# Preparing the second layer in twenty slices, dealing the big product's matmuls singly, and narrowing the stages for the sequence's ends

## What was changed

- `PREPS` goes from 7 to 20. The same preparation work is cut into smaller slices that are spread over the pairs 2 to 21, with the functions split accordingly (`prep_squares` / `prep_kernels`, `prep_scales` / `prep_roots` / `prep_tables`, `prep_mst` / `prep_m13`, `prep_w1`, `prep_m4`, and so on). On TensorE most slices move to the end of a pair.
- The big product is numbered matmul by matmul (`ffn(ly, j, lo, hi)`) and cut at any of them, in the old order. Between the stages v-u, u-t, t-conv, conv-turn and after turn the first layer had 9, 12, 12, 6 and 9 of its 48 matmuls and has 8, 11, 14, 6 and 9; the second layer had 18, 18, 15, 9 and 12 of its 72 and has 13, 17, 20, 10 and 12 (three more for the ranks in both).
- `ends_2` makes 6 x 64 columns in place of 512 and `ends_3` 5 x 64 in place of 512, by TensorE and in the VectorE operations that follow.
- The second layer's first pair is loaded before the first layer's last store but one, and split on GpSimd and ScalarE inside the first layer's last pair; its second pair is loaded earlier too.

```diff
-PREP, PREPS = 2, 7
+PREP, PREPS = 2, 20
...
+        def slide(t, at, by, step, n):
+            one = t[:, :, :, at:at + step * (n - 1) + 1:step]
+            return bass.AP(one.tensor, one.offset, [list(one.ap[0]), [one.ap[1][0] + by, 2]] + [list(d) for d in one.ap[2:]])
...
# GpSimd, last pair (ScalarE's x_next likewise)
                     if not last:
                         x_next(j)
+                    elif not ly["lora"]:
+                        neighbours(0, layers[1])
+                        split_low(0, layers[1])
...
# VectorE, one slice per pair
                 if i == 0:
                     prep_squares(ly, link)
                 elif i == 1:
                     prep_turned(ly, link)
+                    prep_kernels(ly, (0,))
+                elif i == 2:
+                    prep_kernels(ly, (1, 2, 3))
+                elif i == 3:
                     prep_styles(ly, link)
-                elif i == 2:
-                    prep_scales(ly, link)
-                elif i == 3:
+                elif i == 4:
+                    prep_scales(ly)
+                    prep_pack()
+                elif i == 5:
+                    prep_chosen(link)
+                elif i == 6:
+                    prep_roots(ly, link)
+                elif i == 7:
+                    prep_tables(ly, link)
+                elif i == 8:
                     prep_blur_t(ly, link)
+                elif i == 9:
                     prep_blur_n(ly, link)
                     prep_w3(ly, link)
+                elif i == 10:
                     prep_down(ly, link)
...
+                elif i == 18:
+                    prep_b_rows(link, 0)
+                elif i == 19:
+                    prep_b_rows(link, 1)
+                    prep_base(link)
...
+            def ffn(ly, j, lo, hi):
+                s = ly["s"]
+                for i in range(lo, hi):
+                    e, k = ffn_place(ly, i)
+                    part = i % 3
+                    if not k and not part:
+                        if not e:
+                            pe.wait_ge(s["ct_ready"], 4 * j + 2)
+                        pe.wait_ge(s["ffn_out"], block_outs(ly, j, e))
+                    if k == CHUNKS - 2 and not e and not part:
+                        pe.wait_ge(s["ct_ready"], 4 * j + 4)
+                    cols, _ = block_cols(ly, e)
+                    last = mm(ffn_ps[e][:, 0:cols.stop - cols.start], ctf((ct_h, ct_h, ct_l)[part], k),
+                              (fw_h, fw_l, fw_h)[part][:, k, cols], start=not k and not part,
+                              stop=not ly["lora"] and k == CHUNKS - 1 and part == 2, skip_group_check=True)
...
                     for i, (q, sh) in enumerate(((1, 1), (0, 0), (1, 0), (0, -1))):
-                        last = mm(bank[4 + q][:, :], flat(m2[:, i, :, :]),
-                                  y8[:, :, :, 1 + sh:1 + sh + MH].rearrange("p e b m -> p (e b) m"),
+                        last = mm(bank[4 + q][:, 0:6 * NB], flat(m2[:, i, :, :]), slide(y8, 1 + sh, 1, 1, 3),
...
-                            last = mm(bank[2 + e][:, :], flat(m3[:, sh, :, :]), z16[:, e, :, sh:sh + 2 * MH],
+                            last = mm(bank[2 + e][:, 0:5 * NB], flat(m3[:, sh, :, :]), z16[:, e, :, 3 * e + sh:3 * e + sh + 5],
...
                 def body(j, step=None, composed=False):
                     if not composed:
                         stage_v(j)
-                    ffn_begin(ly, j - 1)
-                    ffn_chunk(ly, j - 1, 0)
-                    ffn_chunk(ly, j - 1, 1, (0,))
+                    ffn(ly, j - 1, 0, 8)
                     if not composed:
                         stage_u(j)
...
+                    ffn(ly, j - 1, 8, 19)
                     if not composed:
                         stage_t(j)
...
+                    ffn(ly, j - 1, 19, 33)
                     stage_conv(j, 0)
                     if step is not None:
                         prep_between(step)
                     stage_conv(j, 1)
...
+                    ffn(ly, j - 1, 33, 39)
                     stage_turn(j)
-                    ffn_end(ly, j - 1, True)
+                    ffn(ly, j - 1, 39, 48)
                     if step is not None:
                         prep_after(step)
...
                 def body_lora(j, composed=False):
...
+                    ffn(ly, j - 1, 0, 13)
...
+                    ffn(ly, j - 1, 13, 30)
...
+                    ffn(ly, j - 1, 30, 50)
                     stage_conv(j, 0)
                     stage_conv(j, 1)
                     turn_z(j - 1)
-                    ffn_row(ly, j - 1, 2, range(3, CHUNKS - 2))
+                    ffn(ly, j - 1, 50, 60)
                     stage_turn(j)
-                    ffn_end(ly, j - 1)
+                    ffn(ly, j - 1, 60, 72)
+                    ffn_ranks(j - 1)
```

More of the change, by code:

```diff
@@ L317, in _ @@
                     load_res(ly, j - 1)
+                if not n:
+                    sp.wait_ge(s["x_ready"], 2 * NPAIR)
+                    sp.wait_ge(s["stored"], stores(2))
+                    load_x(second, 0)
+                    sp.wait_ge(zs["bb_ready"], 1)
+                    for ec in range(2):
+                        load_f(second, ec)
                 sp.wait_ge(s["ffn_out"], ffn_outs(ly, NPAIR - 1))
@@ L321, in _ @@
                 if not n:
[L323 to L328, removed]
+                    sp.wait_ge(second["s"]["x_ready"], 2)
+                    load_x(second, 1)
                 sp.wait_ge(s["ffn_out"], ffn_outs(ly, NPAIR))
@@ L401, in _ @@
                                             ALU.subtract).then_inc(s["split_ready"], 1)
-                neighbours(0)
-                split_low(0)
+                if not ly["lora"]:
+                    neighbours(0)
+                    split_low(0)
                 x_next(0)
@@ L441, in prep_mst, with prep_m4 @@
                 last.then_inc(ly["s"]["w1_placed"], 1)
+            def prep_m4(ly, ps):
                 act.wait_ge(ly["s"]["blur_ready"], 1)
-                for p in range(2):
+                for p in ps:
                     for q in range(2):
@@ L468, in prep @@
                 ly = layers[1]
-                if i == 1:
+                if i == 3:
                     prep_late_loads(ly)
                     prep_wt(ly, 0)
-                elif i == 2:
+                elif i == 4:
                     prep_wt(ly, 1)
+                elif i == 5:
                     prep_sqrt(ly)
-                elif i == 3:
-                    prep_mst(ly)
-                elif i == 4:
+                elif i == 6:
+                    prep_m13(ly)
+                elif i == 7:
+                    prep_w1(ly)
+                elif i == 9:
+                    prep_m4(ly, (0,))
+                elif i == 10:
+                    prep_m4(ly, (1,))
+                elif i == 11:
                     prep_m2(ly)
-                elif i == 5:
+                elif i == 13:
                     prep_prior()
@@ L506, in _ @@
                     prep_sqrt(ly)
-                    prep_mst(ly)
+                    prep_m13(ly)
+                    prep_w1(ly)
+                    prep_m4(ly, (0, 1))
                 def fw_high(g0, g1):
@@ L514, in fw_high, with x_high @@
                         nc.scalar.copy(dst, bank[6 + g % 2][:, :].rearrange("p (k e) -> p k e", k=4)).then_inc(s["fw_hi"], 1)
-                def x_high(j, h, first=False):
-                    if not first:
-                        act.wait_ge(s["conv_acc"], 2 * j + h - 1)
+                def x_high(ly, j, h):
+                    s = ly["s"]
                     act.wait_ge(s["d_made"], 2 * j + h + 1)
@@ L522, in x_high, with x_next @@
                     nc.scalar.copy(d_h[h][:, :, 1:QL + 1], d_f[h][:, :, :]).then_inc(s["x_hi"], 1)
+                def x_next(j, h, last):
+                    act.wait_ge(s["conv_acc"], 2 * j + h + 1)
+                    if not last:
+                        x_high(ly, j + 1, h)
+                    elif not ly["lora"]:
+                        x_high(layers[1], 0, h)
                 def v_high(j):
@@ L592, in _ @@
                 w2_high(ly, 1)
-                x_high(0, 0, True)
-                x_high(0, 1, True)
+                if n == 0:
+                    x_high(ly, 0, 0)
+                    x_high(ly, 0, 1)
                 t_high(0)
@@ L612, in _ @@
                 w2_high(ly, 2)
-                x_high(1, 0)
-                x_high(1, 1)
+                x_next(0, 0, False)
+                x_next(0, 1, False)
                 fw_high(g + 4, g + 8)
@@ L677, in prep_squares, with prep_kernels @@
                                 wsq[:, :, :, :].rearrange("p l i k -> p (l i) k"), AX_X, ALU.add).then_inc(s["w2_ready"], 1)
-                for l in range(NL):
+            def prep_kernels(ly, ls):
+                for l in ls:
                     for g in range(2):
                         last = v.tensor_copy(wk[:, l, :, g, :], w_in[:, l, :, :].rearrange("p i k -> p k i"))
```

(135 more changed lines are left out.)

101 lines of the change are left out of this document (24 added, 77 removed).

## What the kernel has to compute

```python
def cond(x, style, weights, biases, mod_w, mod_b):
    out = x
    for i, typ in enumerate(('same', 'upsample', 'same', 'downsample')):
        s = style @ mod_w[i].T + mod_b[i]
        w = SCALE * weights[i] * s[:, None, :, None]
        w = w * rsqrt(sum(w * w, axis=(2, 3)) + EPS)[:, :, None, None]
        out = conv[typ](out, w) + biases[i]          # up and down also blur with (1, 3, 3, 1)
    return out

x = x + einsum('bsd,ed->bse', cond(x, cond_512, L0...), L0_ffn_identity)
h = cond(x, cond_512, L1...)
z = einsum('bth,erh->bter', h, A[active])
alpha = softmax(log(prior + 1e-12) + (h @ router_W.T + router_b)[active])
x = x + h @ W_base.T + b_base + sum_e alpha_e * (z_e @ B_e.T) * 2.0
```

## The kernel as it stood

| | |
|---|---|
| time, median of 3 runs | 1620.59 us (1616.82 to 1621.03) |
| profiled execution: time, span | 1616.13 us, 1614.3 us |
| mean granted TensorE clock | 0.979 of full speed |
| TensorE matmul busy | 1516.0 us (94%), 9655 matmuls |
| VectorE / ScalarE / GpSimd busy | 1045.2 us (65%) / 754.4 us (47%) / 466.3 us (29%) |
| chain that ended last: TensorE, VectorE | 81%, 13% |

### One profiled run, no edit

The page is one execution under the profiler, slowest core; times in us unless marked ns, Lnnn a source line. Parts: engine busy times, 40 slices in busy tenths (PEclk is TensorE's granted clock), DMA queues, the critical chain, the costliest instruction groups (busy, mean ns, idle before and its releaser), DMA issues.

```text
span 1614.3 us, 29276 instructions
## 1 busy us (share of the span) xinstructions
PE 1516.0 (94%) x9655; PEld 1394.1 (86%) x9655; DVE 1045.2 (65%) x2447; ACT 754.4 (47%) x1675; POOL 466.3 (29%) x537
## 2 busy tenths in 40 slices
PE   4888888899999999999988999999999999999998
PEld 4677777788888888888876999999999999999998
DVE  7745676555665565566566676677667766776674
ACT  3434353254544555554443454455445545554452
POOL 2213132132233333223321322332233223322330
PEclk9999998899999999999998999999999999999999
DMA  4251321233333333333233233233323332333221
GB/s 102 79 134 54 100 58 53 58 100 104 104 104 97 85 79 102 104 104 104 78 112 113 63 104 104 78 77 104 104 78 78 104 104 79 77 104 104 80 76 65
DMA packets 54336, 145.72 MB, mean 90 GB/s; under 512 B 17233, under 2 KB 19345, under 8 KB 54306
## 3 DMA queue, kind: packets, MB, share of 16 engines
q1 hardware_dynamic: 53616, 144.96, 33.1%
q10 hardware_dynamic: 690, 0.37, 0.1%
HBM read 111.75 MB, written 33.55 MB: 90 GB/s over the span
## 4 chain that ended last, share of the span: by engine, by line
PE 81%; DVE 13%; issue 3%; DMA 1%; POOL 1%; ACT 1%; DVEq 0%; SPq 0%; ACTq 0%; POOLq 0%
PE bank L1164 25%; PE bank L1166 24%; PE bank L1165 24%; PE bank L1438 4%; DVE conv_buf L1019 2%; DVE tw L1029 2%; DVE tw L1025 1%; PE bank L1311 1%; DVE conv_buf L1022 1%; PE bank L1375 1%; DMA xraw<-x_dram 1%; DVE w_l L848 0%; PE bank L1365 0%; DVE fw_l L929 0%; DVE conv_buf L1041 0%
## 5 line engine op out<-in xcount | busy, mean ns | idle before, releaser
L1164 PE MATMUL bank<-fw_h,ct_h 128*128 128x512 f32 (+2 forms) x1280 | 462.3, 361 | 0.5 <-DVE xout L901 0.5
L1166 PE MATMUL bank<-fw_h,ct_l 128*128 128x512 f32 (+2 forms) x1280 | 454.8, 355 | 0.0
L1165 PE MATMUL bank<-fw_l,ct_h 128*128 128x512 f32 (+2 forms) x1280 | 454.2, 355 | 0.0
L376 POOL COPY conv_buf<-edge 128x4 f32 (+1 forms) x128 | 20.5, 188 | 911.3 <-DVE tw L1029 910.9
L1166 PEld LDWEIGHTS bank<-fw_h,ct_l 128*128 128x128 f32 x1280 | 242.8, 190 | 23.5
L1164 PEld LDWEIGHTS bank<-fw_h,ct_h 128*128 128x128 f32 x1280 | 243.1, 190 | 17.9 <-issue 0.8
L1165 PEld LDWEIGHTS bank<-fw_l,ct_h 128*128 128x128 f32 x1280 | 243.5, 190 | 15.5
L536 ACT ACTIVATE z_h<-bank,lam_pairs 64x256 fp32r<-64x256 f32 (+1 forms) x256 | 113.4, 443 | 214.3 <-PE bank L1166 195.1
L1006 DVE TENSOR_SCALAR z_f<-bank,lam_pairs 64x256 f32<-64x256 f32 (+1 forms) x256 | 115.2, 450 | 146.8 <-PE bank L1166 139.1
L367 POOL TENSOR_TENSOR d_l<-d_f,d_h 128x512 fp32r<-128x512 f32 x128 | 158.0, 1235 | 133.0 <-ACT d_h L522 132.9
L362 POOL TENSOR_TENSOR d_f<-xraw 128x512 f32<-128x512 f32 x128 | 169.6, 1347 | 49.8 <-DMA xraw<-x_dram 29.5
(11 more groups left out here) (219 smaller groups left out, 3108.2 us busy)
## 6 DMA issues: line engine op xcount, KB each, us to landing
xraw<-in_x_dram SPq DMA_DIRECT2D x32, 512.0 KB, 6.6
xres<-in_x_dram SPq DMA_DIRECT2D x32, 512.0 KB, 4.2
x_dram<-xout SPq DMA_DIRECT2D x32, 512.0 KB, 2.9
xraw<-x_dram SPq DMA_DIRECT2D x32, 512.0 KB, 6.2
xres<-x_dram SPq DMA_DIRECT2D x32, 512.0 KB, 4.3
out_dram<-xout SPq DMA_DIRECT2D x32, 512.0 KB, 2.9
xraw<-in_x_dram SPq DMA_DIRECT2D x32, 511.5 KB, 8.0
xraw<-x_dram SPq DMA_DIRECT2D x32, 511.5 KB, 7.6
```

The costliest lines, as they stand in the source:

```text
L1164: mm(out, wh, xh, start=start, stop=False, skip_group_check=True)
L1165: mm(out, wh, xl, start=False, stop=False, skip_group_check=True)
L1166: return mm(out, wl, xh, start=False, stop=stop, skip_group_check=True)
```

## Timing with the edit

The edit saved 4.3% of the run time.

| | before | after |
|---|---|---|
| time, median of 4 runs | 1620.76 us (1616.82 to 1621.03) | 1550.16 us (1547.39 to 1552.18) |
| ratio, 95% interval | | 0.957 (0.955 to 0.959) |
| profiled execution: time, span | 1616.13 us, 1614.3 us | 1552.18 us, 1550.4 us |
| granted clock, mean | 0.979 | 0.992 |
| TensorE matmul busy | 1516.0 us, 94% | 1492.3 us, 96% |

The two profiled executions are 64 us apart: that of before is faster than all four of its runs, and that of after is the slowest of its four.

The account below looks back on a forecast made before the run. TensorE was taken to set the end almost everywhere, so only its idle time, slower clock and columns could be won. Terms 28 + 14 + 6 + 3 - 4 = 47 us gave 1574 us, range 1558 to 1593 us.

Parts of the forecast that it names:

- The preparation, predicted 28 us: First layer's pairs with preparation: twenty smaller slices mostly fit VectorE's free time and keep the clock up, winning 28 us.
- 42 us from a count of matmuls in 200 us: Preparation, 120-320 us: 958 matmuls are about 158 us at the plain pairs' rate; 42 us lost to idle time and clock.
- the two thirds: Preparation: some slices remain chains of linked operations, so only two thirds of the loss was counted as won, 28 us.
- The second layer, predicted 14 us: Second layer's pairs: five more matmuls (0.7 us) ahead of the convolution cover the 0.5 us wait for composed weights, 14 us.
- The start of the second layer, predicted 9 us for columns and wait: Narrower ends save 6 us in two layers; early split of the next layer's input removes its first convolution's wait, 3 us.
- The loss of 4 us for less cover between the stages ahead: Stages v to u and u to t: each pair has fewer matmuls as cover, costing 4 us.
- The strongest way to the other side: Twenty pairs lose 60 us in place of 42 and the second layer's wait only moves earlier: 1639 us; slower had 0.04.
- the sum: Whole kernel: gains of 28, 14, 6 and 3 us less 4 us make 47 us won, giving 1574 us.

## Review

### Why the kernel became faster, and by more than predicted

The main cause is the cut of the second layer's preparation into twenty slices: with the seven old slices put back, and all else of the change kept, the kernel took 1590.5 us in place of 1550.2 us. Second comes the dealing of the second layer's matmuls: put back alone, 1572.2 us. Third is the start of the second layer: by the two traces it is 12.9 us shorter, and 11.0 and 5.3 us of it come back when only the early split or only the narrow columns are undone (one run each, 1558.8 and 1556.7 us). The losses of the four undoings add up to more than the 70.6 us won, so the parts are not independent.

- **The preparation, predicted 28 us.** The claim was that VectorE's slice stands ahead of the output on which TensorE waits, that twenty slices would mostly fit into VectorE's free time, and that short gaps would keep the clock up. The first and the last were right: the longest wait for the turn fell from 7.1 to 3.1 us, TensorE's idle time in the preparation from 30.7 to 16.2 us, and the clock rose from 0.91 to 0.99. The slices fitted only in part: eleven of the twenty pairs still wait for the turn, 16.0 us in all against 21.5 us. What is gone altogether is something that the prediction did not name, three waits of the preparation's own matmuls for VectorE, 8.5 us. The two traces show 30.3 us, 16.6 us of it idle time and 13.7 us less busy time for the same matmuls. That the clock does this was tested: with 69 useless matmuls put into four of the waits of the kernel with seven slices it ran 9.8 us faster, 1580.7 us in place of 1590.5 us, and the clock stayed at 1.00 in these four pairs. What was lost before was 61 us (seven pairs of 30.4 us against plain ones of 21.7), where the prediction read 42 us from a count of matmuls in 200 us. The same count over the whole of the preparation gives 44 us; the rest is that it took the preparation's own matmuls, about 100 of 1023, most of them with few columns, as if they were the product's. Half came back, not the two thirds it counted. The two errors nearly cancel, so that 28 us came close is luck.
- **The second layer, predicted 14 us.** The mechanism was right: five more matmuls ahead of the convolution remove the wait for the composed weights, and with them the 29 pairs have no idle time left. The size was not. The prediction took the 0.51 us of the waits view, for the 27 waits that lay in its window; the 29 pairs had 29, 14.9 us. From start to start a wait costs more: the last matmul ahead of it began at 1124.49 us and the next at 1125.32, 0.83 us, where the ones before it followed each other at 0.16 us. So 0.67 us were lost, and the pairs became 0.65 us shorter, 18.9 us in 29 of them. The difference is that a matmul's row in the trace is 0.32 us long while the next one starts after 0.16 us: its end overlaps the successor, and idle time counted from that end leaves out the overlap that a wait destroys.
- **The start of the second layer, predicted 9 us for columns and wait (6 us of columns in both layers, 3 us of wait).** The direction was right, the size not: the stretch is 12.9 us shorter, 6.3 us in idle time and 6.6 us in busy time for the same 548 matmuls, of which the two narrowed stages make 2.7 us. The prediction counted the wait of 3.2 us but not the clock behind it, although that stretch stood at 0.92, nor TensorE's waits for the low part of the product's matrix, which fell from 7.0 to 4.8 us. Undoing the early split alone brought back a wait of 4.0 us, a clock of 0.92 and 11.0 us, of which 4.7 us are the same matmuls taking longer. The first layer's start is 1.7 us shorter, which is within the 2.0 us by which it differs between five traces of kernels that have the same program there.
- **The loss of 4 us for less cover between the stages ahead.** It did not come: the first layer's plain pairs take 21.6 us against 21.7 us before, and the second layer's pairs have no wait at all. With the seven old slices put back but the new dealing kept, six of the seven pairs took what they took before, within 0.2 us; the last took 3.9 us more, with a longer wait for the turn, whose reason is open.
- **The strongest way to the other side** (each of twenty pairs loses half of what each of seven lost, 60 us, and the second layer's wait only moves) fails in its size: twenty pairs lose 31 us over plain ones (464.8 - 20 x 21.7), and the wait did not move to another stage.

The step that failed is therefore the sum, which priced each wait by its own row in the waits view. Its terms make 47 us where the same stretches measure 64: 19 in place of 14 for the second layer, 13 and 1.7 in place of 9 for the starts and the ends, 30 in place of 28 for the preparation, 0 in place of -4. In the second layer 4.0 of the 4.9 us missed are the overlap of matmuls that a wait destroys; at its start the larger part of what was missed is idle time of other waits and the lower clock, which the row of the 3.2 us wait does not hold. The remaining 7 us lie between the profiled executions and the medians: that of before was 4.6 us faster than the median of its runs, and that of after 2.0 us slower.

In the kernel with the seven slices put back the granted clock went from 1.00 to 0.50 during a wait of 7.0 us and came back after work had begun again, and matmuls of 512 columns followed each other at 0.43 us in place of 0.23 us. The Trainium skill, "TensorE: Matmul & The Clock Gate", section "What's actually happening", says that the engine has two clock states, that the throttled one is its rest state, and that activity releases it; this trace agrees. The end of a matmul's row overlaps its successor here: rows of 0.32 us start 0.16 us apart. The Trainium skill, "Perfetto Trace Analysis", section "Tensor Engine Instruction (MATMUL, LD_WEIGHTS)", says that the end of a matmul is estimated by the profiler and not observed; these rows agree with that.

### What to carry to other kernels

Price a wait of TensorE from start to start of its matmuls, and add what the clock takes behind it; here 0.51 us in the waits view were 0.65 us a pair, and undoing the early split, which brought a wait of 4.0 us at the second layer's start, cost 11.0 us. Preparation that another engine does inside a pipelined loop cost less in many small slices here, 31 us over plain pairs in twenty against 61 us in seven; which size of slice is best was not measured, nor how much of this comes from VectorE's slices and how much from TensorE's and ScalarE's, which were cut together. To tell a wait's own cost from that of the clock, fill it with matmuls that change nothing.

### What was not expected of the hardware

- Useless matmuls can pay: 69 of them in four waits of 3.8 to 7.0 us made the kernel 9.8 us faster, and the granted clock stayed at 1.00 through those four pairs.
- The same wait may or may not lower the clock. After the change, one pair with a wait of 3.1 us had its clock fall (to 0.77 and 0.80 in two steps of 4 us), and so had the kernel in which only the second layer's old dealing was put back, with the same 3.1 us; in the kernels in which only the ends were at full width or only the split was late, the same wait of 3.1 us left it at 1.00. The pair took 26.2 us with the fall and 24.65 us without. A second pair, with a wait of 2.7 us, did the same in the same four kernels (26.4 us and 24.9 us). Together this is 3.1 us, the whole difference between 464.8 and 461.7 us for these twenty pairs, so one trace's 30.3 us for the preparation is uncertain by that much.
- The same work is not the same busy time: in twenty slices VectorE was busy for 1048.9 us and with the seven put back for 1038.7 us, with 2447 instructions in both. The reason is open.
